# Self terms of a neighbour sum written into the diagonal squares of the picked adjacency tiles

## The chip, the cores and the metric

The kernel runs on one core of a Trainium2 chip. The metric is the device time of one execution in microseconds (us). Names of engines: TensorE (PE in the profile, with PEld for its weight loads), VectorE (DVE), ScalarE (ACT), GpSimd (POOL) and SyncE (SP), which only issues DMAs.

## The reference

Two layers work on 4096 rows of 256 features and one 4096 x 4096 adjacency matrix of booleans. The first layer takes for each row the first 16 neighbours (`top_k` on a 0/1 matrix gives the lowest 16 set columns, filled up from the lowest unset ones), averages their features, adds the row itself, and runs a two-matrix perceptron. The second is masked attention.

```python
h = relu(layernorm(x))
# layer 0
_, idx = top_k(adj.astype(float32), 16)
hidden = h + sum(h[idx], axis=1) / 16
x = x + (relu(hidden @ W1 + b1) @ W2 + b2)
# layer 1
h = relu(layernorm(x))
q, k, v = h @ Wq.T, h @ Wk.T, h @ Wv.T
x = x + where(adj.T, softmax(where(adj.T, q @ k.T, -1e30), axis=1), 0) @ v
```

The change concerns `hidden = h + sum/16`, more exactly the `h +`.

## The kernel before

The 4096 rows are cut into eight blocks `b` of 512 (`BLK`), each block into four tiles `e` of 128 rows (`E`). **Phase one** is layer 0 and the projections of layer 1; **phase two** is the attention. A block's neighbour sum `agg[b]` is held in PSUM, features on the partitions (two halves `d` of 128) and the 512 rows of the block along the columns. It is a matrix product over all 4096 rows: `h`, split into a 16-bit high part `h_hi` and a low part `h_lo`, is the stationary operand in 128 x 128 tiles, and `picked` is the moving operand.

`picked[:, b % 2, c*E + e, :]` is a byte matrix: 128 candidates by the 512 rows of block b, 1 where the candidate is one of the row's 16 picks. The bytes are read as 8-bit floats, in which the byte 1 is worth `PICK_BYTE` = 2^-9; `HID_SCALE` brings the sum back to one sixteenth. DMAs bring the adjacency columns into `picked` chunk by chunk (a chunk `c` is 512 candidates), and `pick(b, c)` on VectorE (L439, one operation at L450) ands a chunk with a mask `near` that ScalarE makes (`near_rows(b, c)`, L867, two operations at L872 and L874). Two buffers of `picked` alternate.

On TensorE `sum_picks(b, c)` (L1225) adds one chunk: 4 tiles times 2 parts times 2 halves, 16 matmuls of 512 columns at L1238. After the eighth chunk `add_self(b)` (L1243) adds the row itself with 16 matmuls of 128 columns at L1248, whose moving operand is `ident16`, an identity scaled by 16 times 2^-9. Its last one raises `agg_done`. ScalarE (`hid_high`, L889) and VectorE (`hid_low`, L562) then read `agg`.

The order of work on each engine is written by hand; semaphores join the engines. Block 0 takes its chunks in the order 1 to 7, then 0 (`FIRST`). In each later block b TensorE goes through chunks 0 and 1, `up_all(b-1)` (L1259), chunks 2 and 3, `down(b-1)` (L1278), chunks 4 to 6, `turn_h2(b-1)` (L1288), chunk 7, `add_self(b)`, and the projections `project_q(b-1)` (L1298) and `project_v(b-1)` (L1309). In between stand two small steps for the block after: `turn_pads(b+1)` (L1208) waits for four scans of adjacency rows on VectorE (`counted`), for all eight masks of block b on ScalarE (`near_ready`) and for the padding; `turn_reach(b+1)` (L1216, L1220) waits for the padding and for ScalarE's sums of those scans (`summed`).

VectorE's part of a block: eight `pick`s, four scans (`scan_all(k)`: two `TENSOR_TENSOR_SCAN`s at L417 and L421 of 1024 pairs each, then the small operations at L430 and L432, the last raising `counted`), the low parts of whatever ScalarE rounded (`hid_low`, `h_low` L579, `q_low` L584, `v_low` L588), and the statistics of the layernorm. ScalarE has the masks, `sum_signs(k)` (L884, after scan k), the perceptron's relus (`relu(b, c)`, L895 and L896), and the high parts. GpSimd makes the low parts of the relus (L380), which `down` waits for, and adds a bias to the residual (L377).

After `h_high(6)` in block 7 ScalarE issues four loads of adjacency tiles for phase two (`load_mask`, L953), each of which waits for the one before, and only then `hid_high(7)`. Phase two begins on TensorE with `scores(0, 0)` (L1397), whose first tile waits for `hid_low(7)`.

```python
sum_picks(b, 7)
add_self(b)
if b == 1:
    turn_pads(b + 1)
    pe.wait_ge(w_lo, 5)
project_q(b - 1)
```

## Time and profile before

| what | value |
|---|---|
| median of 3 runs | 1143.32 us (1142.82 to 1143.62) |
| profiled execution, its own time | 1140.53 us |
| its span | 1138.7 us |
| TensorE busy | 1088.6 us, 96% |
| VectorE busy | 883.0 us, 78% |
| ScalarE busy | 685.2 us, 60% |
| GpSimd busy | 373.4 us, 33% |
| phase one, by TensorE's rows | from 0 to 416.3 us |
| phase two | from 419.6 us to the end |

A row of the timeline has the start, the length from the first start to the last end, the engine, the line, the operation, what it writes and reads, and how many were merged; in square brackets the idle time of that engine before it, and who ended it. A matmul's own record is longer than the time it takes of the engine (they overlap), so a pace is read from start to start.

### The profile page before, as it was taken

The numbers are of one execution on the slowest core, as the hardware profiler recorded it, in microseconds if no ns is written. First come the engines' busy times: TensorE is split into PE (matmuls) and PEld (weight loads), VectorE is DVE, ScalarE is ACT, GpSimd is POOL, SyncE is SP. The second block draws the span as 40 slices with busy tenths as digits, with TensorE's granted clock in tenths as the row PEclk, the third lists the DMA queues.
The fourth block names the chain that finished last, engine by engine and source line by source line (L and its number), as shares of the span: only waits on it lengthen the run. The fifth ranks groups of instructions, "written<-read, shape, count | busy, mean of one in ns | idle before, by whom it ended". The sixth has DMA issues, their size and how long they took to land.

```text
span 1138.7 us, 19695 instructions
## 1 busy us (share of the span) xinstructions
PE 1088.6 (96%) x6933; PEld 669.5 (59%) x6933; DVE 883.0 (78%) x981; ACT 685.2 (60%) x719; POOL 373.4 (33%) x188
## 2 busy tenths in 40 slices
PE   7779789999999989989999999999999999999988
PEld 2235445555555545456666666666666666666677
DVE  6769598888883327888788888888888888889870
ACT  6976577878676443365466466466466466465373
POOL 0011022220231111044345345345344344344474
PEclk9899999999999999999999999999999999999999
DMA  9512324244231121210002002002002002002010
GB/s 329 164 64 103 130 77 165 93 149 166 82 104 38 56 93 47 84 38 19 19 28 84 18 28 83 18 28 83 18 28 83 18 28 83 18 28 64 0 37 19
DMA packets 66649, 80.13 MB, mean 70 GB/s; under 512 B 4016, under 2 KB 50480, under 8 KB 66608
## 3 DMA queue, kind: packets, MB, share of 16 engines
q1 hardware_dynamic: 26816, 50.74, 13.5%
q10 hardware_dynamic: 39792, 28.84, 7.8%
q8 instruction: 26, 0.43, 0.2%
q14 instruction: 15, 0.12, 0.0%
HBM read 66.98 MB, written 12.58 MB: 70 GB/s over the span
## 4 chain that ended last, share of the span: by engine, by line
issue 67%; POOL 22%; PE 5%; ACT 3%; DVE 2%; POOLq 1%; DMA 0%; DVEq 0%; ACTq 0%
POOL region L392 18%; POOL region L380 3%; POOL region L377 2%; PE ps L1412 1%; PE ps L1413 1%; PE ps L1414 1%; ACT region L861 1%; ACT v_lo L845 1%; PE ps L1183 1%; PE ps L1188 0%; DVE region L421 0%; PE ps L1186 0%; DVE region L475 0%; ACT region L850 0%; DMA region<-in_adj_cols 0%
## 5 line engine op out<-in xcount | busy, mean ns | idle before, releaser
L392 POOL TENSOR_TENSOR region<-region 128x1024 f16<-128x1024 f32 x128 | 295.4, 2308 | 400.8 <-ACT region L1143 400.7
L1142 ACT ACTIVATE region<-region 128x1024 f16 (+1 forms) x128 | 135.2, 1056 | 291.5 <-DVE region L752 282.6
L1412 PE MATMUL ps<-v_hi,region 128*128 (+1 forms) x1024 | 280.8, 274 | 4.4 <-ACT region L1155 4.4
L1414 PE MATMUL ps<-v_hi,region 128*128 (+1 forms) x1024 | 280.2, 274 | 0.0
L1413 PE MATMUL ps<-v_lo,region 128*128 (+1 forms) x1024 | 279.7, 273 | 0.0
L1397 PE MATMUL ps<-region,kT_hi 128*128 (+1 forms) x1024 | 263.7, 380 | 7.7 <-DVE region L717 4.1
L1238 PE MATMUL ps<-region 128*128 128x512 fp8e4 x1024 | 230.0, 382 | 12.6 <-DVE region L475 10.2
L717 DVE SCALAR_TENSOR_TENSOR region<-region,ps 128x512 f32 (+2 forms) x256 | 168.7, 681 | 58.4 <-PE ps L1397 54.8
L730 DVE TENSOR_TENSOR region<-region 128x1024 f32<-128x1024 f32 x112 | 178.1, 1590 | 18.7 <-DVE region L717 13.4
L1238 PEld LDWEIGHTS ps<-region 128*128 128x128 f16 x1024 | 99.7, 98 | 131.9 <-DVE region L475 12.9
L1397 PEld LDWEIGHTS ps<-region,kT_hi 128*128 (+1 forms) x1024 | 100.1, 98 | 110.5 <-issue 11.4
L752 DVE TENSOR_TENSOR region<-region,ps 128x1024 f32 (+1 forms) x128 | 153.5, 1211 | 12.3 <-PE ps L1426 12.3
L1397 PE MATMUL ps<-region,kT_lo 128*128 (+1 forms) x512 | 153.1, 381 | 0.0
L1143 ACT ACTIVATE region<-region 128x1024 f32 (+1 forms) x128 | 133.3, 1041 | 0.0
L963 ACT ACTIVATE region<-region 128x2048 uint8<-128x2048 uint8 x64 | 121.0, 1895 | 4.5 <-DVE region L717 3.4
L1412 PEld LDWEIGHTS ps<-v_hi,region 128*128 128x128 f16 x1024 | 100.3, 98 | 30.0 <-ACT region L1155 3.7
L1413 PEld LDWEIGHTS ps<-v_lo,region 128*128 128x128 f16 x1024 | 100.6, 98 | 23.5 <-issue 0.6
L1414 PEld LDWEIGHTS ps<-v_hi,region 128*128 128x128 f16 x1024 | 100.2, 98 | 13.1
L380 POOL TENSOR_TENSOR region<-region 128x512 f16<-128x512 f32 x32 | 51.8, 1633 | 160.7 <-ACT region L896 160.5
L377 POOL TENSOR_TENSOR region<-region 128x1024 f32<-128x1024 f32 x8 | 23.5, 2936 | 191.4 <-DMA region<-in_x 126.1
L1397 PEld LDWEIGHTS ps<-region,kT_lo 128*128 (+1 forms) x512 | 50.2, 98 | 60.7 <-issue 0.6
L872 ACT ACTIVATE region<-ps,region 128x1024 uint8<-128x1024 f32 x56 | 62.6, 1118 | 24.0 <-PE ps L1220 21.9
(119 smaller groups left out, 1041.6 us busy)
## 6 DMA issues: line engine op xcount, KB each, us to landing
region<-in_adj_cols SPq DMA_DIRECT2D x64, 256.0 KB, 4.8
region<-in_adj ACTq DMA_DIRECT2D x64, 256.0 KB, 2.7
region<-in_adj SPq DMA_DIRECT2D x28, 512.0 KB, 3.4
x_scratch<-region ACTq DMA_DIRECT2D x8, 512.0 KB, 2.6
q_scratch<-region ACTq DMA_DIRECT2D x8, 512.0 KB, 4.1
region<-q_scratch SPq DMA_DIRECT2D x8, 512.0 KB, 4.2
region<-x_scratch SPq DMA_DIRECT2D x8, 512.0 KB, 3.3
out<-region SPq DMA_DIRECT2D x8, 512.0 KB, 3.0
```

The lines of the kernel that those rows point to most:

```text
L392: nc.gpsimd.tensor_tensor(p_lo[:, slot], p_f[:, slot % 2], p_hi[:, slot], ALU.subtract).then_inc(p_ready, 1)
L717: nc.vector.scalar_tensor_tensor(ring_tile[:, n % RING * 2 + u, :], no_edge[:, jb % NMASK, 2 * (r % 2) + u], NEG, sc[:, bank, :], ALU.mult ...
L730: nc.vector.tensor_tensor(run_max, run_max, ring[:, n % RING], ALU.max).then_inc(maxed, 1)
L752: nc.vector.tensor_tensor(place, place, mc.unsqueeze(1).to_broadcast([P, 2, BLK]), ALU.subtract).then_inc(shifted, 1)
L963: nc.scalar.activation(slot, slot, ACT.Copy, scale=-1.0, bias=1.0).then_inc(flipped, 1)
L1142: nc.scalar.activation(p_hi[:, slot], place, ACT.Exp)
L1143: nc.scalar.activation(p_f[:, slot % 2], place, ACT.Exp).then_inc(exp_done, 1)
L1238: nc.tensor.matmul(agg[b][:, d, :], half[:, c * E + e, d * P:(d + 1) * P], picked8[:, b % 2, c * E + e, :], start=(first and e == 0 and ha ...
L1397: last = nc.tensor.matmul(sc[:, bank, :], kT[s][:, d, bass.ts(tile, P)], q_in[:, i % 2, w, d, :], start=(n == 0), stop=(n == 5))
L1412: nc.tensor.matmul(acc[:, e, 0:D + 1], hi, v_hi[:, tile, 0:D + 1], start=first, stop=False)
L1413: nc.tensor.matmul(acc[:, e, 0:D], hi, v_lo[:, tile, :], start=False, stop=False)
L1414: last = nc.tensor.matmul(acc[:, e, 0:D + 1], lo, v_hi[:, tile, 0:D + 1], start=False, stop=final)
```

## The change

A tile buffer `selves` of four 128 x 128 squares of 16-bit floats is added (1 KB a partition; what is carved behind it moves up by that). `add_selves(b)`, new on VectorE, reads the four diagonal squares of chunk b of block b's picks (candidates 128e to 128e+127 against rows 128e to 128e+127), multiplies them by `PICK_BYTE`, adds `ident16`, and writes `selves`. It waits until block b-1's sum is done and chunk b is picked. `add_self(b)` and its 16 matmuls are gone. In `sum_picks(b, b)` the moving operand is now split along its columns: what is left of the diagonal square, the square itself (from `selves`), what is right of it. The 16 matmuls of 512 columns there become 40: 24 of 128 columns, 8 of 256 and 8 of 384. `agg_done` is raised by the last matmul of the last chunk.

```diff
+            def add_selves(b):
+                if b == 0:
+                    dve.wait_ge(padded, 1)
+                else:
+                    dve.wait_ge(agg_done, b)
+                dve.wait_ge(picks_ready, NB * b + b + 1)
+                dve.wait_ge(consts_ready, 2)
+                corner = picked[:, b % 2, b * E:b * E + 1, 0:1]
+                squares = bass.AP(corner.tensor, corner.offset, [list(corner.ap[0]), [BLK + P, E], [1, P]])
+                nc.vector.scalar_tensor_tensor(selves, squares, PICK_BYTE, ident16[:].unsqueeze(1).to_broadcast([P, E, P]),
+                                               ALU.mult, ALU.add).then_inc(selves_ready, 1)
...
+                if c == b:
+                    pe.wait_ge(selves_ready, b + 1)
+                final = c == (FIRST[NB - 1] if b == 0 else NB - 1)
                 for e in range(E):
                     for half in (h_hi, h_lo):
+                        stops = final and e == E - 1 and half is h_lo
                         for d in range(DC):
-                            nc.tensor.matmul(agg[b][:, d, :], half[:, c * E + e, d * P:(d + 1) * P],
-                                             picked8[:, b % 2, c * E + e, :],
-                                             start=(first and e == 0 and half is h_hi),
-                                             stop=False, skip_group_check=True)
...
+                            weights = half[:, c * E + e, d * P:(d + 1) * P]
+                            begins = first and e == 0 and half is h_hi
+                            for q0, q1 in ((0, E),) if c != b else ((0, e), (e, e + 1), (e + 1, E)):
+                                if q0 == q1:
+                                    continue
+                                own = c == b and q0 == e
+                                last = nc.tensor.matmul(agg[b][:, d, q0 * P:q1 * P], weights,
+                                                        selves[:, e, :] if own else
+                                                        picked8[:, b % 2, c * E + e, q0 * P:q1 * P],
+                                                        start=begins, stop=stops, skip_group_check=True)
+                if final:
+                    last.then_inc(agg_done, 1)
...
                 sum_picks(b, 7)
-                add_self(b)
```

`add_selves` stands on VectorE after `pad_first` (block 0), after `hid_low(0)` (block 1), directly after `pick(2, 2)`, `pick(3, 3)`, `pick(4, 4)`, `pick(5, 5)`, `pick(6, 6)`, and after `pick(7, 7)`.

On TensorE, at the end of block 0 (chunk 0, then the self products, then block 1), there stands before:

```order
98 L1220 MATMUL ps<-ident,region 128x128 x8
99 L1238 MATMUL ps<-region 128x512 x16
100 L1248 MATMUL ps<-ident,region 128x128 x16
101 L1238 MATMUL ps<-region 128x512 x32
102 L1259 MATMUL ps<-region 128x512 x24
```

and now, with the diagonal at e = 0 first and then at e = 1:

```order
98 L1247 MATMUL ps<-ident,region 128x128 x8
99 L1275 MATMUL ps<-region 128x128
100 L1275 MATMUL ps<-region 128x384
...
107 L1275 MATMUL ps<-region 128x128 x2
108 L1275 MATMUL ps<-region 128x256
...
129 L1275 MATMUL ps<-region 128x128
130 L1275 MATMUL ps<-region 128x512 x16
```

The self products are gone from behind the chunk, and the chunk itself is in 40 pieces; row 130 already is chunk 0 of block 1.

On VectorE, in block 4 between `pick(4, 3)` and the scans that `turn_pads(5)` waits for, there stands before:

```order
215 L450 TENSOR_TENSOR region<-region 128x512 [waits cols_loaded0_3,near_ready]
216 L417 SCALAR_TENSOR_TENSOR region<-region 128x1024 [waits summed,rows_loaded0]
217 L450 TENSOR_TENSOR region<-region 128x512 [waits cols_loaded0_4,near_ready]
218 L421 SCALAR_TENSOR_TENSOR region<-region 128x1024 [waits dve_order]
219 L430 TENSOR_TENSOR region<-region 128x16 [waits dve_order,pads_turned]
```

and now, with the new operation at L464:

```order
219 L452 TENSOR_TENSOR region<-region 128x512 [waits cols_loaded0_3,near_ready]
220 L419 SCALAR_TENSOR_TENSOR region<-region 128x1024 [waits summed,rows_loaded0]
221 L452 TENSOR_TENSOR region<-region 128x512 [waits cols_loaded0_4,near_ready]
222 L464 SCALAR_TENSOR_TENSOR region<-region,ident 128x512 [waits consts_ready,picks_ready,agg_done]
223 L423 SCALAR_TENSOR_TENSOR region<-region 128x1024 [waits dve_order]
224 L432 TENSOR_TENSOR region<-region 128x16 [waits dve_order,pads_turned]
```

The second half of scan 18, scan 19 and with it `counted` now stand behind one more operation. The listing names a scan SCALAR_TENSOR_TENSOR; the trace calls it TENSOR_TENSOR_SCAN.

On VectorE in block 2, behind `pick(2, 2)`, there stands before:

```order
129 L450 TENSOR_TENSOR region<-region 128x512 [waits cols_loaded0_2,near_ready]
130 L421 SCALAR_TENSOR_TENSOR region<-region 128x1024 [waits dve_order]
131 L430 TENSOR_TENSOR region<-region 128x16 [waits dve_order,pads_turned]
132 L432 TENSOR_TENSOR region<-region 128x16 [waits dve_order]
133 L450 TENSOR_TENSOR region<-region 128x512 [waits cols_loaded0_3,near_ready]
```

and now:

```order
131 L452 TENSOR_TENSOR region<-region 128x512 [waits cols_loaded0_2,near_ready]
132 L464 SCALAR_TENSOR_TENSOR region<-region,ident 128x512 [waits consts_ready,picks_ready,agg_done]
133 L423 SCALAR_TENSOR_TENSOR region<-region 128x1024 [waits dve_order]
134 L432 TENSOR_TENSOR region<-region 128x16 [waits dve_order,pads_turned]
135 L434 TENSOR_TENSOR region<-region 128x16 [waits dve_order]
```

The end of scan 8 (`counted`, the last of these rows) stands behind the new operation, and ScalarE's `sum_signs(8)` waits for it.

## Rows read from the trace of the kernel before

**Rows 1.** The page's part 1, engines: busy us (share of the span) x instructions

```profile
PE 1088.6 (96%) x6933; PEld 669.5 (59%) x6933; DVE 883.0 (78%) x981; ACT 685.2 (60%) x719; POOL 373.4 (33%) x188
```

**Rows 2.** Busy time by stretch: us, busy us (count) of each engine, PEclk, DMA share, GB/s

```profile
60.00:405.00 345.00, 331.65 (x1924) 179.77 (x1925) 248.09 (x288) 243.90 (x289) 68.61 (x35) 1.00 0.31 104
```

**Rows 3.** The page's part 5: a weight load, busy us, mean ns

```profile
L1238 PEld LDWEIGHTS ps<-region 128*128 128x128 f16 x1024 | 99.7, 98 | 131.9 <-DVE region L475 12.9
```

**Rows 4.** Timeline of TensorE, end of block 0 and start of block 1

```profile
75.60 3.63 PE L1238 MATMUL ps<-region 128*128 128x512 fp8e4 x16 [0.35 <-DVE region L475]
79.07 1.06 PE L1248 MATMUL ps<-ident,region 128*128 128x128 f16 x16
79.96 7.07 PE L1238 MATMUL ps<-region 128*128 128x512 fp8e4 x32
```

**Rows 5.** Timeline of VectorE: an operation of the new one's kind and length

```profile
171.98 0.65 DVE L468 SCALAR_TENSOR_TENSOR region<-ps,region 16x512 uint8<-16x512 f32 x1
```

**Rows 6.** Timeline of VectorE: hid_low(0)

```profile
81.22 1.22 DVE L562 SCALAR_TENSOR_TENSOR region<-ps,region 128x1024 f16<-128x1024 f32 x1 [1.02 <-ACT region L889]
```

**Rows 7.** Timeline, end of block 1, VectorE and TensorE

```profile
118.13 1.22 DVE L579 TENSOR_TENSOR kT_lo<-ps,kT_hi 128x1024 f16<-128x1024 f32 x1 [3.63 <-ACT kT_hi L917]
120.33 1.06 PE L1248 MATMUL ps<-ident,region 128*128 128x128 f16 x16
124.25 0.17 DVE L432 TENSOR_TENSOR region<-region 128x16 f16<-128x16 f32 x1
124.48 0.60 PE L1208 MATMUL ps<-ident,region 128*16 128x128 f16 x4 [3.09 <-DVE region L432]
```

**Rows 8.** Timeline, block 2, ScalarE, TensorE and VectorE

```profile
143.59 1.91 ACT L884 ACTIVATE region<-region 128x2048 bf16<-128x2048 bf16 x1 [3.35 <-DVE region L432]
155.71 5.51 PE L1278 MATMUL ps<-region 128*128 128x256 f16 x48 [1.28 <-POOL region L380]
169.92 0.39 PE L1208 MATMUL ps<-ident,region 128*16 128x128 f16 x4 [1.79 <-DVE region L432]
177.62 1.22 DVE L579 TENSOR_TENSOR kT_lo<-ps,kT_hi 128x1024 f16<-128x1024 f32 x1 [0.21 <-ACT kT_hi L917]
179.60 0.59 PE L1298 MATMUL ps<-kT_hi,region 128*128 128x512 f16 x2
```

**Rows 9.** Timeline, block 4, GpSimd, VectorE and TensorE

```profile
242.35 8.26 POOL L380 TENSOR_TENSOR region<-region 128x512 f16<-128x512 f32 x4 [17.76 <-ACT region L896]
...
249.63 1.01 DVE L432 TENSOR_TENSOR region<-region 128x16 f16<-128x16 f32 x1
250.69 0.39 PE L1208 MATMUL ps<-ident,region 128*16 128x128 f16 x4 [0.39 <-DVE region L432]
```

**Rows 10.** Timeline, block 5, GpSimd, VectorE and TensorE

```profile
287.61 7.22 POOL L380 TENSOR_TENSOR region<-region 128x512 f16<-128x512 f32 x3 [17.91 <-ACT region L896]
293.84 1.01 DVE L432 TENSOR_TENSOR region<-region 128x16 f16<-128x16 f32 x1
297.25 0.38 PE L1208 MATMUL ps<-ident,region 128*16 128x128 f16 x4 [0.21 <-issue]
```

**Rows 11.** Timeline, from phase one to phase two, ScalarE and TensorE

```profile
406.80 10.31 ACTq L953 DMA_DIRECT2D region<-in_adj  x4
417.16 1.02 ACT L889 ACTIVATE region<-ps 128x1024 f16<-128x1024 f32 x1 [9.41 <-DMA region<-in_adj]
419.59 1.02 PE L1397 MATMUL ps<-region,kT_hi 128*128 128x512 f16 x4 [3.30 <-DVE region L562]
```

**Rows 12.** Timeline of TensorE: the sum of block 0 begins

```profile
39.65 13.40 PE L1238 MATMUL ps<-region 128*128 128x512 fp8e4 x48 [4.15 <-DVE region L475]
```

**Rows 13.** Busy time by stretch after three waits of TensorE, columns as in rows 2

```profile
39.65:45.50 5.85, 5.85 (x14) 2.09 (x15) 4.04 (x12) 5.79 (x10) 0.00 (x0) 0.50 0.72 219
...
124.50:127.00 2.50, 2.50 (x9) 1.03 (x10) 0.00 (x0) 2.50 (x3) 0.00 (x0) 0.50 0.55 199
419.60:424.00 4.40, 4.40 (x21) 2.02 (x22) 3.10 (x4) 3.34 (x3) 0.00 (x0) 1.00 0.29 119
```

More of the change, by code:

```diff
@@ L151, in two_layers @@
         reach = carve([NB * 2 + 2], F32, 4)
+        selves = carve([E, P], F16, 2)
         st6 = carve([LN + 1, E, 6], F32, 4)
@@ L226, in two_layers @@
             "ln0_stats", "ln0_std_done", "ln0_scale", "ln0_h_done", "h_hi_ready", "h_ready"))
+        selves_ready = sem("selves_ready")
         counted, summed, pads_turned, padded, reach_turned = (sem(s) for s in (
@@ L537, in _ @@
             pad_first()
+            add_selves(0)
             split_h(0)
@@ L598, in _ @@
             hid_low(0)
+            add_selves(1)
             pick(1, 2)
@@ L624, in _ @@
             pick(2, 2)
+            add_selves(2)
             scan(8, 1)
@@ L654, in _ @@
             pick(3, 3)
+            add_selves(3)
             scan_all(14)
@@ L680, in _ @@
                 pick(b, 4)
+                if b == 4:
+                    add_selves(b)
                 scan(4 * b + 2, 1)
@@ L683, in _ @@
                 pick(b, 5)
+                if b == 5:
+                    add_selves(b)
                 pick(b, 6)
+                if b == 6:
+                    add_selves(b)
                 scan_all(4 * b + 3)
                 pick(b, 7)
+                if b == 7:
+                    add_selves(b)
                 scan(4 * b + 4, 0)
@@ L1335, in _ @@
             sum_picks(0, FIRST[NB - 1])
-            add_self(0)
             for b in range(1, NB):
```

9 lines of the change are left out of this document (removed).

## The prediction

> **What bounds the kernel now.** I read the page's engine list first: TensorE is busy for 96% of the span, VectorE for 78% [rows 1]. The change touches only phase one, so next comes the table by stretch: from 60 to 405 us TensorE is busy for 331.65 of 345 us at the full clock [rows 2]. It sets the pace there, with 13 us of waits. The timeline shows where they lie and for whom, and that decides which of the saved matmuls are worth anything: time that TensorE saves just ahead of a wait only lengthens the wait. In block 1 it waits 3.09 us for scan 7 [rows 7], in block 2 1.28 us for GpSimd's low parts and 1.79 us for scan 11 [rows 8], in block 4 0.39 us for scan 19 [rows 9], in blocks 5 and 6 0.21 us each ahead of `turn_pads`, of which block 5 is shown [rows 10]. The last wait is the 3.30 us between the phases [rows 11].
>
> **What the change saves on TensorE.** The 16 self products run from 79.07 to 79.96 us: 0.89 us, 55.6 ns each [rows 4]. The chunk before them, 16 matmuls of 512 columns, runs from 75.60 to 79.07: 217 ns each. From these two widths a column costs (217 - 55.6) / 384 = 0.42 ns and a matmul 1.8 ns beside its columns. The split makes 24 more matmuls out of the same columns: 24 x 1.8 = 0.04, say 0.05 us. Net 0.84 us a block, over eight blocks 6.7 us, if all of it lay on the path. A weight load lasts 98 ns [rows 3], and each piece has one of its own, but the self products show loads and matmuls at a pace of 55.6 ns, so a load is hidden even behind 128 columns. That the moving operand changes between 8 and 16 bits isn't in the trace in this form; both kinds run at the same pace by themselves, so I take nothing for it.
>
> The Trainium skill, "TensorE: Matmul & The Clock Gate", section "Back-to-back issue gap", speaks against this: for a stream of load and matmul pairs it gives some 81 ns at 128 columns and 131 ns at 512. By that (an estimate) a block's chunk and self products take 16 x 131 + 16 x 81 = 3.39 us before and, between the two widths on a straight line, about 3.6 us after, so the change would cost TensorE time. [Rows 4] disagree: 55.6 and 217 ns in this very stream. I go by the rows.
>
> **What it adds on VectorE.** Eight operations over 512 elements. The nearest row is another SCALAR_TENSOR_TENSOR over 512 elements: 0.65 us [rows 5]. One over 1024 takes 1.22 us [rows 6], so 0.6 is the lower bound; a wait for GpSimd behind which it falls could make it 1.5. I take 0.65. On GpSimd, ScalarE and the DMA queues nothing is added.
>
> **Block by block**, as the shift of TensorE against the trace (minus is earlier):
>
> *Block 0.* `add_selves(0)` falls near 38 us, ahead of waits of VectorE for ScalarE, and is absorbed. The self products at 79.07 go: block 1 starts 0.84 us earlier. There the first product of chunk 1 needs `selves`, which VectorE makes after `hid_low(0)`. That one starts at 81.22, waiting for ScalarE, which waited for the self products [rows 6]. With both moved: 81.22 - 0.8 + 1.2 + 0.65 = 82.3 us; TensorE asks at 75.60 + 3.52 + 3.47 = 82.6. No wait, but only 0.3 us to spare. Shift -0.84.
>
> *Block 1.* The self products at 120.33 stand directly ahead of the 3.09 us wait for scan 7. Scan 7 starts when `h_low(0)` is done, and this follows TensorE's `turn_h2(0)` [rows 7]. That moved by -0.84 + 0.05 = -0.79. The wait grows to 4.0 us and eats this block's 0.89. Shift -0.79.
>
> *Block 2.* `add_selves(2)` delays scan 8 by 0.65. ScalarE waits for exactly that (idle 3.35 us), and then makes the relus from which GpSimd's low parts come, for which TensorE waits 1.28 us [rows 8]. So `down(1)` stands at -0.79 + 0.65 = -0.14. VectorE works without a real pause up to scan 11, the next wait (1.79 us): again -0.14. The self products would now go, but `project_q(1)` needs `h_low(1)`, done at 177.62 + 1.22 = 178.84, while TensorE starts it at 179.60: at most 0.7 is gained. Shift -0.84.
>
> *Block 3.* VectorE has waits for ScalarE behind `add_selves(3)`, TensorE has none in the block. Shift -0.84 + 0.05 - 0.89 = -1.68.
>
> *Block 4.* `turn_pads(5)` is held by scan 19 already now [rows 9]. The scans follow from `h_low(2)` and thus from `turn_h2(2)`, at -0.79 or so, and `add_selves(4)` adds 0.65: -0.14. TensorE comes 0.9 us and more earlier than before and waits about 1.9 instead of 0.39. Everything won in block 3 is lost here. Then 0.05 - 0.89. Shift -0.98.
>
> *Blocks 5 and 6.* `turn_pads` waits for the eighth mask of ScalarE, not for a scan; the mask follows the relus, whose pace GpSimd's low parts set. Three of these take 7.22 us [rows 10], against four in 8.26 in block 4: the two engines hinder one another, as a small operation of VectorE shows that takes 1.01 us here and 0.17 elsewhere [rows 7, 9, 10]. `add_selves` moves the scans against GpSimd's work, so the collisions fall otherwise; the 0.21 us may go or stay. Each block gives 0.84, and with half of the 0.21: 0.95. Shift after block 6: -0.98 - 1.9 = -2.9.
>
> *Block 7.* Nothing. ScalarE issues the four loads at 406.80, right behind `turn_h2(6)`; they hold its queue for 10.31 us, then come `hid_high(7)` at 417.16 and the scores at 419.59 [rows 11]. The self products at 410 lie beside that, and the wait between the phases grows from 3.30 to about 4.1 us. What counts is the shift at `turn_h2(6)`, -2.9, less what phase one may still lose in thin margins (block 1, block 3): -2.7. Phase two has nothing changed and moves as a whole.
>
> Against the profiled execution's own 1140.53 us this is 1137.8; it is 0.24% below the median of the runs, so the median is forecast at 1143.32 - 2.7 = 1140.6 us.
>
> **The rivals.**
> *VectorE sets the pace in every block from 4 on.* If the scans, with 0.65 us more each, hold `turn_pads` in blocks 5 and 6 too, these give 0.2 instead of 0.95: -0.98 - 0.4 = -1.4, 1141.9 us. For it: block 4, and VectorE's longer stalls behind GpSimd. Against it: scan 23 ends at 294.85, 2.4 us ahead of `turn_pads(6)` at 297.25 [rows 10].
> *VectorE's additions hide everywhere.* If the collisions with GpSimd fall so that blocks 2 and 4 lose nothing, seven times 0.84 less block 1: -5, 1138.3 us. Against it: both waits for scans are there now.
> *The clock falls.* After a wait of 4.15 us TensorE ran at half clock (0.50) for the next 5.85 us, after one of 3.09 in block 1 for 2.5 us, after the 3.30 us between the phases not at all [rows 11 to 13]. The last grows to 4.1. If it then falls there for 2.5 to 5.85 us, 1.3 to 2.9 us of work are lost where TensorE sets the pace: -2.7 + 2.1 = -0.6, 1142.7 us. The longer wait in block 1 can do the same, with some slack behind it.
> *Slower: the pieces don't hide their weight loads.* If each of the 24 more pieces costs its load of 98 ns, a block pays 2.35 us against 0.89 saved. Chunk b then costs 1.5 us more net in six blocks, 8.8 in all, less some that falls into waits: +7, 1150 us. It turns from gain to loss at 0.89 / 24 = 37 ns a piece. Against it are [rows 4], though those have a run of equal widths and types.
>
> **How the numbers follow.** The forecast 45%; VectorE's pace 20%; hidden everywhere 7%; the clock 20%; the weight loads 8%. Range: the last case is left out, together with the far ends of the others; from 1138.6 (most of the hidden case) to 1144.4 us (both falls of the clock at their long end on top of VectorE's pace). A measurement here can tell about 0.2%, 2.3 us. Faster by more than that: four fifths of the forecast (the rest lies just inside), the hidden case and a little of the others, 45%. Slower: the weight loads and the worst of the clock, 10%. Same: 45%.
>
> **What would show it.** L1275 pieces of 128 columns at 56 ns from start to start; L464 eight times at 0.65 us; the wait ahead of `turn_pads(2)` near 4.0, of `down(1)` near 1.9, of `turn_pads(5)` near 1.9 us; no wait at the first product with `selves` in any block; `turn_h2(6)` 2.7 to 2.9 us earlier; the four loads still 10.3 us and behind them 4.1 us of idle TensorE at full clock after. A shift of other than -0.1 at `down(1)` and `turn_pads(5)`, or a clock of 0.50 after 416 us, would make it wrong.

## The result, and the profile after

The changed kernel takes 1134.16 us in the median of 6 runs (1133.39 to 1137.18), the kernel before 1143.07 us beside it (1139.28 to 1143.62, 6 runs): ratio 0.9939, 95% interval 0.9924 to 0.9954. It is 8.9 us faster where 2.7 were forecast, and 4.4 us below the range, which ended at 1138.6. The profiled execution took 1134.69 us, 5.84 less than that of before.

The page's part 1 of the changed kernel:

```profile
PE 1083.2 (96%) x6997; PEld 673.4 (59%) x6997; DVE 888.8 (78%) x989; ACT 684.8 (60%) x719; POOL 374.6 (33%) x188
```

Against [rows 1] TensorE has 64 matmuls and as many loads more, and VectorE eight operations: the change is in. The trace's view of the new operation (count, duration in ns as lowest/median/highest, first and last start):

```profile
L464 DVE SCALAR_TENSOR_TENSOR region<-region,ident x8: 681/693/1490, 38.4 to 385.6; 128x512 f16<-128x512 uint8 x8
```

TensorE's timeline, end of block 0 to the first products of `up`, and then the waits that the prediction named:

```profile
76.47 10.65 PE L1275 MATMUL ps<-region 128*128 128x128 f16 x96 [0.35 <-DVE region L490]
86.96 1.25 PE L1287 MATMUL ps<-region 128*128 128x512 f16 x5
...
124.57 0.59 PE L1235 MATMUL ps<-ident,region 128*16 128x128 f16 x4 [3.98 <-DVE region L434]
156.58 1.17 PE L1306 MATMUL ps<-region 128*128 128x256 f16 x9 [2.01 <-POOL region L382]
170.80 0.39 PE L1235 MATMUL ps<-ident,region 128*16 128x128 f16 x4 [1.80 <-DVE region L434]
252.00 0.39 PE L1235 MATMUL ps<-ident,region 128*16 128x128 f16 x4 [2.23 <-DVE region L434]
297.44 0.39 PE L1235 MATMUL ps<-ident,region 128*16 128x128 f16 x4
403.93 0.82 PE L1316 MATMUL ps<-ident,region 128*128 128x128 f32 x6
```

Two diagonal chunks in 80 pieces and one whole chunk of 16 run without a gap from 76.47 to 86.96, 10.49 us. Before, from 75.60 to 86.87 us, the same chunks and 16 self products took 11.27 ([rows 4], and the row that follows them):

```profile
86.87 1.47 PE L1259 MATMUL ps<-region 128*128 128x512 f16 x6
```

The waits of 3.09, 1.28 and 0.39 us [rows 7 to 9] are now 3.98, 2.01 and 2.23, the 0.21 us of [rows 10] is gone. `turn_h2(6)` starts at 403.93 instead of 405.67. Up to here the profile does in kind what was forecast, though 1.74 us is less than the 2.9 of the forecast. From there on, the boundary between the phases in the changed kernel:

```profile
405.06 8.15 ACTq L980 DMA_DIRECT2D region<-in_adj  x4
...
413.27 1.02 ACT L916 ACTIVATE region<-ps 128x1024 f16<-128x1024 f32 x1 [7.25 <-DMA region<-in_adj]
...
415.69 1.02 PE L1423 MATMUL ps<-region,kT_hi 128*128 128x512 f16 x4 [1.97 <-DVE region L578]
```

The four loads take 8.15 us where they took 10.31, and the wait is 1.97 us where it was 3.30 [rows 11] and 4.1 was forecast. The DMA view of just this stretch shows why. Its first line is GB/s in 40 slices, then the queues (packets, MB, share) and the issues (count, KB each, median us to landing). Before, from 406.8 to 417.2 us:

```profile
GB/s 0 0 0 63 118 211 295 240 81 0 4 10 10 16 20 4 0 0 0 0 0 112 207 329 299 61 0 0 0 0 0 85 189 286 321 114 14 0 0 0
...
q8 instruction: 1, 0.02, 1.1%
...
region<-in_adj ACTq DMA_DIRECT2D x4, 256.0 KB, 3.0
```

After, from 405 to 413.3 us:

```profile
GB/s 0 0 0 0 0 64 259 306 343 235 57 0 0 0 0 0 0 12 138 308 345 338 121 0 0 0 0 0 0 0 62 138 321 338 318 87 0 0 0 0
...
q10 hardware_dynamic: 1584, 0.79, 31.7%
...
region<-in_adj ACTq DMA_DIRECT2D x4, 256.0 KB, 2.5
```

In the kernel before the first load moves most of its data and then trickles at 4 to 20 GB/s for some 2 us. In this stretch lies one packet of queue q8, 16 KB of the kind `instruction`. r6 and r7 below show that its place moves with the number of instructions ahead of it in TensorE's program. Such packets come some 22 us apart, before at 386, 406 and 432 us, after at 372, 394 and 418 (the start of the 2 us stretch that shows each). One load of before lands 4.5 us after its issue:

```profile
region<-in_adj ACTq DMA_DIRECT2D x1, 256.0 KB, 4.5
```

The third difference is in phase two, in the table by stretch (us, then busy us and count of each engine, PEclk, DMA share, GB/s). Both kernels wait 3.28 us ahead of `scores(1, 3)`. Before, the wait and the stretch behind it:

```profile
491.67 1.04 PE L1397 MATMUL ps<-region,kT_hi 128*128 128x512 f16 x4 [3.28 <-DVE region L717]
...
491.70:496.00 4.30, 4.30 (x13) 1.68 (x14) 3.46 (x4) 4.30 (x5) 3.14 (x2) 0.61 0.21 63
```

After:

```profile
487.78 1.04 PE L1423 MATMUL ps<-region,kT_hi 128*128 128x512 f16 x4 [3.28 <-DVE region L744]
...
487.80:492.00 4.20, 4.20 (x27) 2.61 (x28) 4.13 (x6) 4.20 (x5) 3.02 (x2) 1.00 0.22 64
```

The granted clock is 0.61 behind the same wait in the one and 1.00 in the other: it sat at 1.2 GHz for most of that stretch in the kernel before. So the 5.84 us between the profiled runs are 1.74 at `turn_h2(6)`, 2.16 more up to `scores(0, 0)` (-3.90 there), and 1.9 behind it, nearly all at this place. The 1.74 would be 2.60 had the profiled run of after not lost 0.86 us in block 0 to a fall of the clock (told below).

### The profile page after: what moved, and what is told of

Read it like the earlier page. It is cut to its first block, busy times and chain, and to the rows that moved or that the text cites. A ratio compares the mean times of both kernels' runs of the same rounds, so it can differ in the third digit from the quotient of the medians.

```text
span 1132.9 us, 19847 instructions
## 1 busy us (share of the span) xinstructions
PE 1083.2 (96%) x6997; PEld 673.4 (59%) x6997; DVE 888.8 (78%) x989; ACT 684.8 (60%) x719; POOL 374.6 (33%) x188
## 4 chain that ended last, share of the span: by engine, by line
issue 66%; POOL 23%; PE 5%; ACT 3%; DVE 2%; POOLq 1%; DMA 0%; DVEq 0%; ACTq 0%
POOL region L394 18%; POOL region L382 3%; POOL region L379 2%; PE ps L1438 1%; PE ps L1440 1%; PE ps L1439 1%; ACT region L888 1%; ACT v_lo L872 1%; PE ps L1210 1%; PE ps L1215 0%; DVE region L423 0%; PE ps L1213 0%; DVE region L490 0%; ACT region L877 0%; POOLq L393 0%
## 5 line engine op out<-in xcount | busy, mean ns | idle before, releaser
L1275 PE MATMUL ps<-region 128*128 128x512 fp8e4 (+4 forms) x1216 | 232.7, 351 | 10.8 <-DVE region L490 8.5
L1275 PEld LDWEIGHTS ps<-region 128*128 128x128 f16 x1216 | 111.5, 99 | 122.6 <-DVE region L490 9.9
```

Of the source, the lines that this page charges most:

```text
L1275: last = nc.tensor.matmul(agg[b][:, d, q0 * P:q1 * P], weights, selves[:, e, :] if own else picked8[:, b % 2, c * E + e, q0 * P:q1 * P], s ...
```

## The experiments

**Theories.** S: the change gives only its own shift, and the loads and the clock differ for reasons of their own. A, the fetch: the change adds 128 TensorE instructions, which moves the packets of q8 out of the chain of loads. C, the clock: the kernel before loses more time at half clock than the changed one. Rival to A: GpSimd or VectorE beside the loads. Rival to C: something in phase two that isn't the clock. In the expectations "theory A", "theory B" and "theory C" are as they are told there, and A is not the same in all of them.

What the traces of all kernels but r10 to r13 show, in us (start of `turn_h2(6)`; length of the chain of loads; wait ahead of `scores(0, 0)`; its start; from there to the end of the span):

| kernel | turn_h2(6) | chain | wait | scores(0, 0) | to the end | median |
|---|---|---|---|---|---|---|
| before | 405.67 | 10.31 | 3.30 | 419.59 | 719.1 | 1143.07 |
| after | 403.93 | 8.15 | 1.97 | 415.69 | 717.2 | 1134.16 |
| r2 after again | 404.97 | 8.41 | 2.23 | 416.99 | 717.1 | 1135.41 |
| r3 split only | 406.29 | 8.46 | 1.38 | 418.36 | 719.1 | 1139.89 |
| r4 selves unused | 407.83 | 9.94 | 2.92 | 421.38 | 721.3 | 1142.88 |
| r5 no self term | 403.35 | 8.55 | 2.42 | 415.50 | 720.2 | 1135.73 |
| r6 before, fetch moved | 418.51 | 8.75 | 1.74 | 430.87 | 717.4 | 1150.94 |
| r7 after, fetch inside | 419.33 | 10.79 | 4.60 | 433.73 | 720.3 | 1155.31 |
| r8 before, loads on SP | 408.63 | | 0 | 419.10 | 720.3 | 1137.91 |
| r9 after, loads on SP | 403.18 | | 0 | 412.81 | 717.3 | 1133.21 |
| r14 before, busy | 406.99 | 10.06 | 1.32 | 420.65 | 717.4 | 1139.12 |
| r15 after, busy | 404.31 | 8.86 | 0.95 | 416.78 | 718.5 | 1134.44 |
| r16 before, SP, busy | 406.53 | | 0 | 417.00 | 715.8 | 1135.15 |
| r17 after, SP, busy | 405.02 | | 0 | 414.65 | 718.3 | 1131.96 |

The kernel before, run beside each group, took 1142.52 us (r2 to r5), 1142.19 (r6 to r9), 1140.23 (r10 to r13) and 1141.45 (r14 to r17). The four groups ran on four chips and are compared within themselves; the changed kernel as it is was run beside the first comparison and as r2 only.

Two more traces with the loads on ScalarE aren't in the table: r12 (chain 9.94 us) and r13 (8.50). Of the twelve such traces five have a packet of q8 inside the chain, and it takes 9.94 to 10.79 us (before, r4, r7, r12, r14); seven have none inside, and it takes 8.15 to 8.86 (after, r2, r3, r5, r6, r13, r15).

### The parts of the change: r2 to r5

r2 is the changed kernel once more, with no edit.

> The changed kernel once more, unchanged, for a second trace and more times. Theory A (the change itself is worth some 2.6 us up to turn_h2(6), the rest of the 8.9 us of the medians came from where TensorE's clock happened to fall and from how long the four loads took): the times spread over several us, the median may move by 1 to 3 us towards the kernel before, and the second trace has its half clock at other places than the first. Theory B (something of the change acts behind phase one in each run): again 8 to 9 us below the kernel before, the four loads again some 8.2 us instead of 10.3.

r3 keeps the self products and only splits chunk b:

```diff
-                            nc.tensor.matmul(agg[b][:, d, :], half[...], picked8[:, b % 2, c * E + e, :], ...)
+                            for q0, q1 in ((0, E),) if c != b else ((0, e), (e, e + 1), (e + 1, E)):
+                                if q0 == q1:
+                                    continue
+                                nc.tensor.matmul(agg[b][:, d, q0 * P:q1 * P], half[...],
+                                                 picked8[:, b % 2, c * E + e, q0 * P:q1 * P], ...)
```

> The kernel before with the own chunk in 40 pieces; the self products stay. It asks for the price of the split alone. By the prediction 0.05 us a block, so 0.4 us in all, within noise: 1142 to 1144 us, and 24 more matmuls of 128 columns start 56 ns apart. If the pieces do not hide their weight loads, a block costs 2.3 us more and the kernel some 15 us more.

r4 has `add_selves` on VectorE, but TensorE works as before and nobody reads `selves`:

```diff
+            add_selves(0)   # defined, and called for each block, as in the change
...
                 sum_picks(b, 7)
                 add_self(b)
```

> The kernel before with VectorE's eight new operations, which nobody reads; TensorE's work is that of before. It asks for the price of VectorE's part alone. By the prediction 0.65 us each; it counts where scans are waited for, in block 2 (0.65) and in block 4 (0.65), so +1.3 us and perhaps up to 2 with blocks 5 and 6: 1144 to 1145 us. If the operations only move the collisions with GpSimd, it could gain up to 1 us.

r5 is the kernel before without the self products and with nothing in their place:

```diff
                 sum_picks(b, 7)
-                add_self(b)
```

> The kernel before without the 16 self products of each block and with nothing in their place: the row's own term is missing from the neighbour sum. It asks what their removal alone is worth. By the prediction 0.89 us in blocks 0 and 2 to 6, none in blocks 1 and 7, with a little less in block 2 where h_low(1) follows, so about -5.2 us: 1138 us. Theory B would want 8 us or more from here, with a part of it behind phase one.

Measured: r2 1135.41 us (ratio 0.9939, 0.9923 to 0.9956), so the gain stands again, 7.1 us. r3 1139.89 (0.998, 0.9968 to 0.9992), r4 1142.88 (1.0003, 0.9987 to 1.0019), r5 1135.73 (0.9953, 0.9936 to 0.9971). No step of the prediction explains r3: it only adds work to TensorE, its `turn_h2(6)` is 0.62 us late, and yet it is 2.6 us faster than before. In its trace the q8 packet lies at 400 us, ahead of the loads (407.43), and the chain takes 8.46. r4 adds no instruction to TensorE, only VectorE's eight, and takes as long as before where 1 to 2 us more were expected; the packet lies at 410 us, within the loads, and the chain takes 9.94 with the same gap. Timeline of both, r3:

```profile
407.43 8.46 ACTq L953 DMA_DIRECT2D region<-in_adj  x4
```

and r4, with the GB/s line and q8 from 409 to 419 us:

```profile
408.97 9.94 ACTq L980 DMA_DIRECT2D region<-in_adj  x4
```

```profile
GB/s 0 0 0 0 104 248 328 289 80 0 6 10 8 18 18 4 0 0 0 0 0 55 250 301 295 146 2 0 0 0 0 0 197 336 256 227 33 0 0 0
...
q8 instruction: 1, 0.02, 1.0%
```

That led to theory A. r5, with 256 instructions fewer (128 matmuls and their loads), has its packet between 402 and 404 us, just ahead of the chain (404.48), and takes as much off as the change: beside leaving the term out, the 40 pieces and the eight additions of VectorE cost next to nothing. r5 lies 6.8 us under before where 5.2 were expected; the shorter chain, 8.55 us, is a part of that.

### The fetch: r6 and r7

```diff
+            for _ in range(96):                 # 128 in r7, on the changed kernel
+                pe.sem_inc(idle_steps, 1)
             pe.wait_ge(masks_ready, 3)
```

> The kernel before, with 96 more instructions at the start of TensorE's program that only raise a semaphore of their own, while TensorE waits for its first data. Nothing else is changed. In the trace of before, TensorE's instruction DMA (queue q8) falls at 406 to 408 us, into the chain of the four loads (406.80, 10.31 us); 96 instructions more should bring it some 8 us forward, to about 398. Theory A (the fetch makes the chain longer): the chain lasts 8.2 to 8.5 us, the wait between the phases is about 1.5 us instead of 3.30, turn_h2(6) stays at 405.7, the median is 2 to 4 us under before. Theory B (the chain's length in the changed kernel came from somewhere else, for instance from what GpSimd or VectorE do beside it): the chain stays at 10.3 us and the time within 0.5 us of before.

> The changed kernel, with 128 such instructions at the start of TensorE's program. The fetch that falls at 418 us in the changed kernel should fall some 11 us earlier, at about 407, into its chain of loads (405 to 413 us). Theory A: the chain lasts about 10 us instead of 8.15, the wait between the phases 3.8 to 4.1 us instead of 1.97, as forecast first, and the median is 2 to 4 us above the changed kernel, 1136 to 1138 us. Theory B: the chain stays at 8.2 us and the median at 1134.

One step was wrong: the added instructions aren't hidden. Each costs some 126 ns at the start (96 of them move `turn_pads(1)` by 12.05 us), so the medians of 1150.94 and 1155.31 us say nothing by themselves. The boundary does. r6, the chain with its GB/s line (419.6 to 428.4 us; no q8 packet in it), and TensorE behind it:

```profile
419.65 8.75 ACTq L955 DMA_DIRECT2D region<-in_adj  x4
...
430.87 1.02 PE L1401 MATMUL ps<-region,kT_hi 128*128 128x512 f16 x4 [1.74 <-DVE region L564]
```

```profile
GB/s 0 0 0 0 0 126 233 298 337 135 63 0 0 0 0 0 0 5 121 256 349 342 119 0 0 0 0 0 0 21 100 56 291 342 282 96 5 0 0 0
```

r7, where the packet lies at 422 us:

```profile
420.47 10.79 ACTq L982 DMA_DIRECT2D region<-in_adj  x4
...
433.73 1.86 PE L1427 MATMUL ps<-region,kT_hi 128*128 128x512 f16 x4 [4.60 <-DVE region L580]
```

```profile
region<-in_adj ACTq DMA_DIRECT2D x1, 256.0 KB, 5.0
...
q8 instruction: 1, 0.02, 0.6%
```

The kernel before loses its long chain, 8.75 for 10.31 us, the changed one gets it, 10.79 for 8.15, with one load at 5.0 us to landing, and its wait becomes 4.60 us, near the 4.1 of the forecast. Theory A holds, in both directions; what GpSimd and VectorE do was moved as a whole, later in both runs, and can't account for opposite signs. The twelve chains above say the same. Behind the 4.60 us the clock fell:

```profile
433.80:438.00 4.20, 4.20 (x14) 1.56 (x14) 2.80 (x4) 3.14 (x3) 0.00 (x0) 0.66 0.31 125
```

Corrected for the shift of 12.05 at `turn_pads(1)`, r6 has a median of 1138.9, 3.3 us under the kernel before beside it, of which the shorter wait is 1.6; its runs have a mean granted clock of 0.9918, those of before beside it 0.9891. r7 less its own shift of 15.39 is 1139.9, 4.5 to 5.8 us above the changed kernel's two medians, more than the 2 to 4 expected: the longer wait and the fall behind it.

### The loads off the path: r8 and r9

```diff
@@ SyncE, behind load_q(1)
+            sp.wait_ge(summed, (NB - 1) * E)
+            sp.wait_ge(counted, (NB - 1) * E)
+            for jb in range(NMASK):
+                if jb:
+                    sp.wait_ge(adj_in_loaded, 16 * jb)
+                sp.dma_start(adj_in[:, jb % NMASK].bitcast(U8),
+                             adj_v[jb, :, :, bass.ts(0, BLK)]).then_inc(adj_in_loaded, 16)
@@ ScalarE
-                if b == NB - 1:
-                    for jb in range(NMASK):
-                        load_mask(0, jb)
                 hid_high(b)
```

> The kernel before, with the four loads of phase two issued by SyncE behind load_q(1) instead of by ScalarE ahead of hid_high(7), under the same waits. If the loads are all that separates the phases, hid_high(7) runs at about 411 us, the wait of 3.30 us goes, and scores(0, 0) starts at 416.3 us: 3 to 4 us less than before (1138.5 to 1140). If add_mask or another step is late next (the masks are flipped on ScalarE behind the projections), under 1.5 us of it is left at the end.

> The changed kernel with the same move of the four loads. Then no fetch and no wait of ScalarE stands between the phases in either kernel, and this one against r8 is the change alone: if the shift at turn_h2(6), 1.7 to 2.9 us, is all that the change itself gives, the two differ by 2 to 3 us (this one at 1132 to 1133.5); if the change gives 6 us for a reason inside the phases, they differ by 5 to 6 us, and this one is no faster than 1134 less the 2 us of the wait that is left.

r8 took 1137.91 us (0.9957, 0.9943 to 0.9971), r9 1133.21 (0.9923, 0.9902 to 0.9944). `hid_high(7)` in r8 now waits for the products, not for a DMA, and TensorE goes on without a wait in both; r8:

```profile
414.06 1.02 ACT L896 ACTIVATE region<-ps 128x1024 f16<-128x1024 f32 x1 [3.33 <-PE ps L1252]
...
419.10 1.02 PE L1401 MATMUL ps<-region,kT_hi 128*128 128x512 f16 x4
```

r9:

```profile
412.81 1.02 PE L1427 MATMUL ps<-region,kT_hi 128*128 128x512 f16 x4
```

r8 gained a little more than expected. The boundary was worth 4.3 us to the kernel before and some 2 to the changed one (by the ratios 0.9923 and 0.9939, 1.8). But the two still differ by 4.7, not by the 2 to 3 expected, and in the profiled runs r8's phase two is 3 us longer, with a lower clock. That does not make the 4.7 a matter of the clock: over all their runs the two have the same mean granted clock (0.9902 and 0.9900), and the four runs of r8 at 0.992 take 1136.23 to 1137.92 us, the two of r9 1131.83 and 1132.72. The change itself is worth more than the 2 to 3 us that I had read from the profiled pair; how much, the last section adds up.

### The clock, first try: r10 to r13

Dummy products into an unused bank hold TensorE busy in its waits:

```diff
+            def keep_busy(bank, times):
+                for _ in range(times):
+                    nc.tensor.matmul(bank, ident16[:], ident16[:].unsqueeze(1).to_broadcast([P, E, P]),
+                                     start=True, stop=True, skip_group_check=True)
...
+            pe.wait_ge(consts_ready, 5)                                # r10, r11
             for n in range(NB - 1):                                    # r10, r11
+                keep_busy(pa[:, 2, :], {0: 14, 4: 10}.get(n, 0))
                 sum_picks(0, FIRST[n])
...
                 if b == 1:                                             # r10, r11
+                    keep_busy(pa[:, 0, :], 10)
                     turn_pads(b + 1)
...
+            keep_busy(ps[:, 2, :], 8)                                  # r12, r13, ahead of scores(0, 0)
...
                 if not last_acc:                                       # all four
+                    keep_busy(ps[:, 2, :], 12)
                     scores(i, 1)
```

> r8 (the kernel before with the four loads on SyncE) with dummy products of 512 columns into an unused bank where TensorE waits 3 us or more: 14 ahead of block 0's first chunk, 10 ahead of its fifth, 10 ahead of turn_pads(2), 12 ahead of scores(1, 1). They lie inside the waits and are meant only to hold the clock. Theory A (the part of the gain beyond the products and the fetch is clock that the kernel before loses in more of its runs): the runs lie closer together than the 5 us of r8 and the median is 1 to 3 us under its 1137.9, at 1135 to 1137, with granted clock 1.00 behind these waits. Theory C (the clock plays no part): the median stays at 1137.9.

> r9 (the changed kernel with the four loads on SyncE) with the same dummy products. Here neither the fetch nor the clock differs from r10, and what is left between the two is the change itself: 2.6 us if the shift at turn_h2(6) of the two profiled runs holds, 3.5 us if the kernel before usually waits 1.2 us and not 0.39 at turn_pads(5), as in two of the runs since. Theory A: 1131.5 to 1133.5. If the two differ by the 4.7 us of r8 against r9, the clock was not what stood between them.

> The kernel before, loads where they were, with 8 dummy products in the wait between the phases and 12 ahead of scores(1, 1). The fetch stays where it is (the dummies stand behind it), the chain stays at about 10.3 us, the wait of 3.30 us is filled to half. Theory A: the clock is held behind 419 and 491 us, the slowest runs of before (to 1146 or 1147) go, and the median falls by 1.5 to 3 us, to 1139 to 1140.7. Theory C: no change.

> The changed kernel with the same two sets of dummy products. Its wait between the phases is 2.0 us only and the clock seldom falls behind it, so under theory A little changes: 1133 to 1135 us; what it does gain is the wait ahead of scores(1, 1). Against r12 the difference should be the 2.6 to 3.5 us of the change and the 2.0 us of the fetch, 4.6 to 5.5 us, where the kernels as they are differ by 8.9.

Medians 1139.94, 1134.59, 1142.03 and 1138.33 us (ratios 0.9987, 0.9942, 1.0011 and 0.9980): all above what theory A gave. I had put the last dummies in the wrong place. r12, TensorE at the start of query block 1:

```profile
481.54 0.66 PE L1426 MATMUL ps<-ident,region 128*128 128x128 f32 x4 [1.13 <-DVE region L734]
482.03 2.75 PE L1328 MATMUL ps<-ident 128*128 128x512 f16 x12
...
494.11 1.04 PE L1402 MATMUL ps<-region,kT_hi 128*128 128x512 f16 x4 [3.29 <-DVE region L717]
```

The wait of 3.29 us still comes after them: it stands ahead of `scores(1, 3)`, not `scores(1, 1)`, and the dummies cost 2.5 us (481.54 to 494.11 is 12.57 us; before, 481.57 to 491.67, 10.10). These four runs decide nothing on the clock of phase two. r10 and r11 do say something of the change: with the loads on SyncE, the same dummies and the same mean granted clock (0.9955 and 0.9957) they differ by 5.3 us.

### The clock, in the right place: r14 to r17

```diff
-                if not last_acc:
-                    keep_busy(ps[:, 2, :], 12)
-                    scores(i, 1)
...
+                if not last_acc:
+                    keep_busy(ps[:, 2, :], 12)
                 if score:
                     scores(i, 3)
```

r14 and r15 are r12 and r13 with this, r16 and r17 are r10 and r11.

> In r10 to r13 the 12 dummy products ahead of scores(1, 1) lay on the path: scores(0, 0) to the wait behind it took 2.5 us longer in all four, and the 3.29 us wait came after them. Here they stand where the wait is, ahead of scores(1, 3). The kernel before, with these and the 8 dummies between the phases. Theory A (clock): the falls behind 419 and 491 us are gone, the median is 1 to 2 us under the kernel before measured beside it, and the stretch from scores(0, 0) to the end is 717.2 us as in the changed kernel, not 719.1. Theory C: unchanged.

> The changed kernel with the same dummies in the same two waits. Theory A: 0 to 1 us under 1134.2, and the difference to r14 is the change's shift at turn_h2(6) of 2.6 to 3.5 us and the 2.0 us of the loads, 4.6 to 5.5 us. If it is still 7 or more, something in phase two differs that isn't the clock.

> r10 with its last 12 dummies moved into the wait. It took 1139.94; without the 2.5 us that they cost it, 1137.4 us, and 2 less if the clock is now held behind 491 us: 1135.4 to 1137.4.

> The same for r11 (1134.59 us): 1130.5 to 1132. This is the changed kernel with the loads off ScalarE and the clock held, and should beat both kernels. Against r16 neither loads nor clock differ: the change alone should give the 3.35 us that the marks of r10 and r11 show at scores(0, 0), up to 4 us with what the other runs of before lose at turn_pads(5).

| | median (runs) | ratio to before |
|---|---|---|
| r14 | 1139.12 (1137.59 to 1141.09, 12) | 0.9978 (0.9967 to 0.9989) |
| r15 | 1134.44 (1133.84 to 1137.06, 6) | 0.9942 (0.993 to 0.9954) |
| r16 | 1135.15 (1134.60 to 1136.05, 6) | 0.9949 (0.9937 to 0.9961) |
| r17 | 1131.96 (1129.37 to 1134.71, 5) | 0.9909 (0.9894 to 0.9924) |

r14, the dummies inside the wait, and the clock behind it:

```profile
489.29 2.75 PE L1328 MATMUL ps<-ident 128*128 128x512 f16 x12
492.73 1.04 PE L1402 MATMUL ps<-region,kT_hi 128*128 128x512 f16 x4 [0.69 <-DVE region L717]
```

```profile
491.70:496.00 4.30, 3.61 (x21) 1.78 (x20) 3.98 (x5) 4.30 (x6) 2.75 (x2) 1.00 0.21 63
```

r16, behind block 1's wait, where the kernel before had 0.50 in [rows 13]:

```profile
124.60:127.00 2.40, 2.40 (x15) 1.11 (x15) 0.00 (x0) 2.40 (x3) 0.00 (x0) 1.00 0.62 188
```

Twenty products that compute nothing make the kernel before 2.3 us faster (r14), with its chain still at 10.06 us. The changed kernel gains nothing measurable from the same dummies (ratio 0.9942 against 0.9939 of r2). So falls of the clock behind these two waits cost the kernel before about 2 us of its median. That the two kernels differ by as much in what the clock costs them doesn't follow. The 25 runs of before beside r2 have a mean granted clock of 0.9892, the six of r2 0.9910; a straight line through those 25 gives 0.64 us for each thousandth, which makes some 1.2 us of the 7.1 (an estimate). Between r14 and r15 it is the other way round, 0.9933 against 0.9918, so their 4.7 us, within the 4.6 to 5.5 expected, is rather too little.

r16 against r17, with loads and fetch out of the way too, leaves 3.2. This isn't the change alone at equal clock either, since the dummies didn't hold r17's clock: its five runs have 0.992 to 0.999 and spread over 5 us, r16's six 0.996 to 0.998. The two of r17 at 0.999 take 1129.37 and 1129.46 us, 5.1 to 5.8 less than r16's fastest run and its median. The profiled run of r17 is its slowest. Its clock fell behind the wait at `turn_pads(5)`, which the change had made longer (2.23 us), and behind one near the end that no dummies fill:

```profile
251.50:255.10 3.60, 3.60 (x20) 2.50 (x21) 3.56 (x4) 1.99 (x2) 0.00 (x0) 0.53 0.47 146
1080.90:1088.00 7.10, 5.62 (x27) 4.00 (x28) 5.49 (x7) 3.53 (x6) 4.68 (x3) 0.52 0.01 2
```

r16 has 1.00 in both:

```profile
251.50:255.10 3.60, 3.53 (x33) 3.04 (x34) 2.96 (x4) 3.05 (x4) 0.00 (x0) 1.00 0.40 143
1080.90:1088.00 7.10, 3.72 (x34) 3.08 (x33) 4.11 (x6) 5.61 (x8) 6.25 (x4) 1.00 0.00 0
```

The change also acts in block 7 once the loads are off the path. Its last chunk, TensorE in r16:

```profile
407.41 3.62 PE L1242 MATMUL ps<-region 128*128 128x512 fp8e4 x16
410.86 1.06 PE L1252 MATMUL ps<-ident,region 128*128 128x128 f16 x16
411.75 0.59 PE L1302 MATMUL ps<-kT_hi,region 128*128 128x512 f16 x2
```

and r17:

```profile
405.89 3.68 PE L1279 MATMUL ps<-region 128*128 128x128 f16 x40
409.40 0.59 PE L1330 MATMUL ps<-kT_hi,region 128*128 128x512 f16 x2
```

4.34 us against 3.51: 0.83 saved, and with no wait behind it this block's share counts as well. r17 is the version that beats both kernels, 2.2 to 3.5 us under the changed one.

## Why the prediction was wrong

The sum, for the 7.1 us between r2 and the kernel before beside it: 3.4 us are the change itself up to `turn_h2(6)` (over the traces, below); 1.6 the chain of loads (from `turn_h2(6)` to `scores(0, 0)` before, r12 and r14 take 13.55 to 13.92 us, after, r2, r13 and r15 11.76 to 12.47); 1.2 the clock by the granted clocks, or 2.4 by what the dummies of r14 and r15 take off the difference. That is 6.2 to 7.4. With the loads off the path the traces give the change its 3.44 and the 0.83 of block 7, 4.3 us. The 3.2 of r16 against r17 become as much when their mean granted clocks, 0.9977 and 0.9960, are set equal at 0.64 us a thousandth (an estimate); the medians of r8 and r9, and of r10 and r11, at equal clock, differ by 4.7 and 5.3, and what they have over 4.3 isn't accounted for. The first comparison gave 8.9; what it has over 7 isn't accounted for, beyond that the runs of before differ by up to 8 us among themselves.

**The savings on TensorE: right.** 0.84 us a block was forecast; 0.83 was measured in block 7, and 0.77 at `up(0)`, where 0.84 less the 0.05 of the next split chunk was forecast. The pieces keep the pace of [rows 4], with their loads hidden, and the change of type between pieces costs nothing. So the rival of unhidden weight loads is out, and the rows were right against the rule's 81 and 131 ns. The same section of the Trainium skill ("TensorE: Matmul & The Clock Gate", "Back-to-back issue gap") also has a formula for single matmuls, columns / 2.4 + 2.5 ns; the trace agrees with that one, 55.6 ns at 128 columns and 217 at 512 [rows 4].

**The cost on VectorE: right.** 0.69 us for 0.65 in seven blocks; 1.49 in block 6, as the bound allowed. In block 0 it isn't absorbed at once: the wait ahead of the first chunk is 4.63 us instead of 4.15, but by 60.7 us only 0.1 is left of that.

**Block by block: right in kind, small errors in size.** The changed profile ran at half clock behind its wait at 60.7 us, which the profile of before did not; it had lost 0.86 us by `turn_pads(1)`. Counted from there, the shifts are:

| at | forecast | measured |
|---|---|---|
| `up(0)` | -0.79 | -0.77 |
| `down(1)` | -0.14 | +0.01 |
| `project_q(1)` | -0.84 | -0.68 |
| `turn_pads(5)` | -0.14 | +0.45 |
| `turn_h2(6)` | -2.9 | -2.60 |

The waits were forecast at 4.0, 1.9 and 1.9 us and came out at 3.98, 2.01 and 2.23. No wait stands at `turn_pads` in blocks 5 and 6, so VectorE doesn't set the pace there, and the waits at `down(1)` and `turn_pads(5)` grew, so its additions don't hide everywhere either: both of these rivals are out. One term was misread for want of a second trace: the 0.39 us at `turn_pads(5)` [rows 9]. In seven traces in which TensorE and VectorE do the old work up to there, it is 0.39 in two (before, r12) and 1.22 to 1.26 in five (r6, r8, r10, r14, r16), and in all six others `turn_pads(5)` comes 0.8 to 1.8 us later, counted from `turn_pads(1)`, than in the trace of before. From `turn_pads(1)` to `turn_h2(6)` these seven take 332.49 us (before) to 334.29 with a median of 333.37, the eight of the changed kernel 329.89 to 331.51 with a median of 329.93. The profile of before was the luckiest of its kind, so the usual gain is nearer 3.4 than 2.6. The two slowest of the changed kernel, r2 and r17 (331.5), are those whose clock fell behind the wait of 2.23 us at `turn_pads(5)`: it costs 1.6 us, and none of the seven old traces, with 0.39 to 1.26 us of wait there, shows it. The prediction's list of waits also left out one of 2.39 us in block 1, at 135.22; it is 2.38 after, so nothing hung on it.

**Block 7: wrong, and the step that failed first.** "The four loads hold its queue for 10.31 us" was taken as a constant and the wait forecast to grow to 4.1 us. It was 8.15 and 1.97. Of the 10.31 us, some 2 were an instruction fetch that fell into the chain. The change added 128 instructions to TensorE, and the fetch came some 12 us sooner, at 394. That shortened the way to `scores(0, 0)` by 2.16 us in the profiled pair, where the forecast gave nothing. I had priced the added matmuls by their time only, not by where they put the fetches; r7 shows that with the fetch inside, the forecast of the wait would have been right or even low.

**"Phase two has nothing changed and moves as a whole": wrong.** The program there is unchanged, but its clock isn't given. I weighed a fall of the clock only as something that the change could cause, at the boundary. The kernel before already had 2.3 us in its median that two sets of dummies take away, and the changed one had not. The forecast was made against a median, but its terms came from one execution 2.8 us below it.

The rival "the clock falls" had the right thing and the wrong sign: it made the changed kernel slower.

**What stays open.** The wait ahead of `scores(1, 3)` is 3.28 us in both kernels. Why the clock falls behind it in some executions and not in others isn't settled by these traces: of the fourteen without dummies in that wait it stayed up in three (after, r2, r6) and fell in eleven, of both kernels (r7, r9, r11 and r13 are changed kernels). So the 1.9 us there between the two profiled runs can't be put down to the change. Nor is it shown how the 2.3 us of r14 divide between the two places, nor where the changed kernel's higher mean clock comes from. That the shorter boundary wait (1.97 for 3.30 us) spares it a fall fits r6, whose median fell by 1.7 us more than its wait, but r4 fell there after 2.92 us and the profile of before did not after 3.30. A further wait, of 3.4 us near the end, was never filled; the clock fell behind it in 16 of the 18 traces (not in r9 and r16), of both kernels; what filling it would give isn't shown.

## What to carry to other kernels

Before a serial chain of DMAs is taken as a constant, look for a packet of an instruction queue inside it: a change in the number of that engine's instructions moves it, as it did for TensorE here, and with it the end of the chain; better still, take such a chain off a path that others wait for, as r8 and r9 do. Leaving out small products is worth their full pace where no wait follows, and nothing where one does, so count savings from wait to wait. Where TensorE waits around 3 us, take at least two traces and the spread of the runs before a term is read, since the clock behind such a wait is a part of the median that one profile may not show, and filling the wait with idle products can be worth a good part of the edit (2.3 us here). The granted clock of each run tells whether two medians were taken at the same clock; read it before a remainder is put down to the change or to the clock.

## What the hardware showed that was not expected

- One 16 KB instruction packet on q8 held up a 256 KB load by 2 us: 4.5 and 5.0 us to landing instead of 2.5, with the load trickling at 4 to 20 GB/s meanwhile. By the Trainium skill ("DMA: Bandwidth & Descriptors", section "Why a DMA increments its semaphore by 16 and not by 1") a load over 128 partitions is spread over 16 DMA engines and counts as landed only when all have reported. The trace agrees so far as the last packets of one load come late while nothing else moves; that they lay on the engine of the fetch isn't shown.
- Raising a semaphore 96 times from TensorE's queue, with nothing else to do, took 12.05 us, 126 ns each.
- Dummy products over three waits of block 0 and block 1 and one of query block 1 bring r16's mean granted clock to 0.998, where the runs of before have 0.983 to 0.995, and its runs within 1.5 us of one another, where those of before spread over 5 to 8. The same dummies in r17 left its runs at 0.992 to 0.999 and 5 us apart.
- The clock fell to half not only behind waits of 3 us and more: in r2 and r17 it fell behind one of 2.23 us (granted clock 0.53 from 251.5 to 255.1 us in r17), and this cost 1.6 us by `turn_h2(6)`. In eleven traces it fell behind the one of 2.39 us in block 1.
